# Which engine makes the half-precision exponentials at steps 6 to 15 of an attention

**Trace summary.** One profiled execution on the slowest core, in us unless ns is written; L12 is line 12 of the kernel. 1 busy time (PEld: TensorE's weight loads), 2 busy tenths in 40 slices (PEclk: granted clock), 3 DMA queues, 4 the chain that ended last, 5 costly groups with the idle time before them and its releaser, 6 DMA issues.

```text
span 4234.8 us, 76027 instructions
## 1 busy us (share of the span) xinstructions
PE 3804.9 (90%) x26064; PEld 2277.8 (54%) x26064; DVE 3471.1 (82%) x5739; ACT 2912.1 (69%) x5917; POOL 1320.9 (31%) x1072
## 2 busy tenths in 40 slices
PE   5998989989898998989999898998989899898974
PEld 1655646556464655646455464655646465564653
DVE  5888979798897878979788897979879788897972
ACT  3867758586785867768586785857768586775842
POOL 1022415233151422405242141523405142241426
PEclk9999999999999999999999999999999999999986
DMA  5110303012030300302021030200203021020001
GB/s 96 24 24 11 55 16 61 23 34 49 6 64 16 60 24 15 61 10 55 20 38 37 5 56 14 54 20 11 53 9 54 14 43 26 4 51 14 19 22 30
DMA packets 175287, 137.65 MB, mean 33 GB/s; under 512 B 78463, under 2 KB 153675, under 8 KB 174920
## 3 DMA queue, kind: packets, MB, share of 16 engines
q0 software_dynamic: 44560, 79.86, 10.7%
q1 hardware_dynamic: 129830, 52.75, 5.1%
q10 hardware_dynamic: 530, 0.18, 0.0%
HBM read 91.45 MB, written 60.40 MB: 36 GB/s over the span
## 4 chain that ended last, share of the span: by engine, by line
PE 56%; DVE 25%; ACT 9%; issue 8%; POOL 1%; DMA 1%; DVEq 0%; POOLq 0%; ACTq 0%
PE ps L740 17%; PE ps L712 15%; DVE att L1431 6%; PE ps L589 5%; DVE att L1429 4%; PE ps L603 4%; PE ps L689 4%; PE ps L677 3%; ACT att L1011 2%; DVE flat L1163 2%; PE ps L769 2%; PE ps L618 2%; ACT th L903 2%; ACT att L1008 2%; PE ps L797 2%
## 5 line engine op out<-in xcount | busy, mean ns | idle before, releaser
L1431 DVE TENSOR_TENSOR att<-att 128x785 f16<-128x785 f32 x1600 | 1552.1, 977 | 151.7 <-ACT att L1011 89.0
L1011 ACT ACTIVATE att<-ps 128x785 f32<-128x785 f32 x1600 | 1328.7, 832 | 171.1 <-PE ps L712 125.7
L740 PE MATMUL ps<-att,v 128*128 128x393 f16 (+1 forms) x6400 | 1340.3, 332 | 67.5 <-DVE att L1431 33.4
L712 PE MATMUL ps<-kA 128*128 128x393 f16 (+1 forms) x3200 | 1058.8, 331 | 26.1 <-ACT att L1011 19.2
L712 PE MATMUL ps<-kB,kA 128*128 128x393 f16 (+1 forms) x3200 | 1057.6, 330 | 0.0
L551 POOL DMA_INDIRECT out_dram<-fo,fidx x560 | 679.4, 1213 | 1093.6 <-DVE fo L1477 841.3
L740 PEld LDWEIGHTS ps<-att,v 128*128 128x128 f16 x6400 | 601.8, 98 | 578.0 <-DVE att L1431 92.8
L539 POOL DMA_INDIRECT expert_records<-rec,slot x400 | 485.9, 1215 | 1212.0 <-DVE slot L1334 1095.0
L1429 DVE CAST att<-att 128x785 f16<-128x785 f32 x1008 | 590.9, 586 | 94.3 <-ACT att L1011 53.3
L1008 ACT ACTIVATE att<-ps 128x785 f16<-128x785 f32 x592 | 493.7, 834 | 141.0 <-PE ps L712 133.3
L903 ACT ACTIVATE th<-ps,b2c 128x784 f32<-128x784 f32 x320 | 286.8, 912 | 267.9 <-PE ps L604 146.1
(11 more groups left out here) (190 smaller groups left out, 3646.1 us busy)
## 6 DMA issues: line engine op xcount, KB each, us to landing
frec<-expert_records SPq DMA_DIRECT2D x70, 528.0 KB, 3.8
xpa<-in_x_dram POOLq DMA_DIRECT2D x32, 784.0 KB
xpb<-in_x_dram POOLq DMA_DIRECT2D x32, 784.0 KB
out_dram<-rec SPq DMA_DIRECT2D x16, 768.0 KB
out_dram<-fo,fidx POOLq DMA_INDIRECT x560
expert_records<-rec,slot POOLq DMA_INDIRECT x400
expert_records<-fillrec POOLq DMA_DIRECT2D x1, 2112.0 KB, 15.4
att<-in_L_ffn_w_dram SPq DMA_DIRECT2D x2, 512.0 KB
```

Source lines behind the costliest of these rows:

```text
L712: last = nc.tensor.matmul(dst, kA[:, P * m:P * m + P], keys[:, u * UQ + off:u * UQ + off + n], start=keys is kA, stop=keys is kB)
L740: last = nc.tensor.matmul(dst, v3[:, m, 0:2 * D], part[:, k % HR, off:off + n], start=m == 0 and part is eh, stop=m == NT - 1 and part is el)
L1011: nc.scalar.activation(e32[:, g % ER, :], pair(2 * (g % 2)), ACT.Exp, scale=float(D) ** -0.5, accum_out=rs[:, m, u:u + 1]).then_inc(s_exp, 1)
L1431: nc.vector.tensor_tensor(el[:, g % HR, :], e32[:, g % ER, :], eh[:, g % HR, :], ALU.subtract).then_inc(s_el, 1)
```

**Old kernel.**

| what | value |
|---|---|
| median of 3 runs | 4240.88 us (4240.38 to 4243.77) |
| profiled execution | 4236.56 us, span 4234.8 us |
| mean granted TensorE clock | 0.958 |
| TensorE (PE) busy | 3804.9 us, 90% |
| VectorE (DVE) busy | 3471.1 us, 82% |
| ScalarE (ACT) busy | 2912.1 us, 69% |
| L1008, second exponential | x592, 493.7 us, 834 ns each |
| L1429, cast on VectorE | x1008, 590.9 us, 586 ns each |

**Computes.**

```python
def _L0_attn_ref(inputs):
    d_k = jnp.asarray(inputs.shape[-1], dtype=inputs.dtype)
    scores = jnp.einsum('bnd,bmd->bnm', inputs, inputs) / jnp.sqrt(d_k)
    weights = jax.nn.softmax(scores, axis=-1)
    context = jnp.einsum('bnm,bmd->bnd', weights, inputs)
    return context
...
h = h + _L0_attn_ref(_layernorm(h, axis=-1))
h = h + _L0_ffn_ref(_layernorm(h, axis=-1), ...)
```

**Change tried.**

`twice(g)` holds for steps 0 to 5 instead of 0 to 15, and as before for every fourth step after. So at steps 6, 7, 8, 10, 11, 12, 14 and 15 the high part is cast by VectorE, ahead of the subtraction.

```diff
     def twice(g):
-        return g < 16 or g % 4 == 1
+        return g < 6 or g % 4 == 1
```

**Effect.** Change in run time: +0.53%.

The kernel with the change took 4262.16 us (median of 5 runs, 4260.7 to 4266.18), the kernel before 4240.38 us beside it (median of 5, 4237.74 to 4243.77). The ratio is 1.0053, with a 95% interval from 1.0039 to 1.0066: slower by about 22 us. The forecast was 4250 us, with a range up to 4262 us; the time lies just outside it. The profiled execution has a span of 4260.4 us, against 4234.8 us.

A forecast was written before the change was run, and what follows sets the result against it. ScalarE was taken to limit steps 6 to 15, with VectorE taking over after the change; 0.6 to 0.8 us lost in each of 15 attentions and a little won in the first made about 9 us: 4250 us, between 4235 and 4262.

The forecast's parts named there:

- where VectorE takes over: From the exponential of step 11, VectorE has casts, subtractions and routing pieces of steps 12 to 15, about 10 us without gap.
- ScalarE's saved exponentials bring little: Steps 6 to 15: 8 exponentials fewer save ScalarE 5.8 us an attention, of which little can be got back.
- the cast of step 16 comes late: VectorE at step 16: the cast would start near 1395.0 us instead of 1394.00, and TensorE's products follow with hardly any slack.
- The first attention, without routing pieces: The first of 16 attentions: a little would be won there.
- 1384.9 us for the exponential of step 11: ScalarE at step 11: its exponential was expected some 0.5 us earlier, at 1384.9 us.
- The exponentials saved only make that good: Steps 6 and 7: casts bring the low parts 1.2 us later, and ScalarE's saved exponentials only make up for that.
- 0.6 to 0.8 us lost in each: Each of the 15 attentions with routing pieces was to lose 0.6 to 0.8 us.
- The way to the other side: Strongest case for a gain: VectorE's delay absorbed, TensorE's win kept, about 4233 us; faster by over 0.2% had chance 0.19.
- the rings and the lag of three steps: Within the case for a gain: the ring of four and the three-step lag absorb VectorE's delay.
- half a microsecond of TensorE's: From about step 11 TensorE's 1.34 us a step would limit, against 1.44 us, winning at most half a microsecond.

**Why the prediction was right in direction and wrong in size.**

**The main cause.** VectorE reaches the half-precision parts of step 16 late in each of the 15 attentions that carry routing pieces, TensorE's products wait for it there, and nothing behind gives the delay back: they come 1.63 us later, 24.9 us over the 15 attentions in the profiled execution, against 22 us measured in time. The delay has two parts. 0.94 us arise from step 11 to 16, where VectorE has no gaps left and now needs 10.08 us instead of 9.15. 0.69 us are there at the subtraction of step 11 already, because the casts of steps 6 and 7 stand in VectorE's queue ahead of the low parts (the fp16 remainders of the normed tokens, L1201) that TensorE must transpose for the next keys: TensorE waits longer, and in 9 of the 15 attentions it does the work behind that wait at a granted clock of 0.5. With casts at steps 10 to 15 alone the kernel took 4251.65 us, 11.9 more than the kernel before beside it (4239.76); with casts at steps 6 and 7 alone 4249.94 us, 10.2 more. With all eight casts and the low parts put ahead of step 7's it took 4238.81 us, no different from before. With all eight casts and 8 matmuls in TensorE's wait, whose results nothing reads, that half clock was gone and the kernel took 4251.76 us.

**Direction, and where VectorE takes over: right.** The prediction said that ScalarE's saved exponentials bring little, that the cast of step 16 comes late because casts, subtractions and routing pieces follow each other without a gap, and that TensorE waits for it. It put that cast about 1.0 us later; in attentions at full clock it is 1.1 us later, and TensorE's wait at step 16 is 1.17 us. The first attention, without routing pieces, gained 0.9 us, as was thought. The prediction's 1384.9 us for the exponential of step 11, half a microsecond early, fits that exponential's end (1385.35 us in the kernel before) and not its start (1384.53).

A subtraction takes 977 ns for 785 elements and a cast 569 ns. The Trainium skill, "VectorE: DVE Perf Modes", in its section on the TRN2 errata, gives (N + 151) / 0.96 ns for an fp32 addition of two tensors, from which 975 ns can be estimated for 785 elements; the trace agrees, with 977 ns for a subtraction of an fp16 from an fp32 tensor.

**"The exponentials saved only make that good": wrong, and the largest miss.** The prediction saw the low parts come 1.2 us later (1.1 us were measured) and took the delay for paid, with the exponential of step 11 about 0.5 us earlier. That holds in the 6 attentions whose clock stayed full: the exponential starts 23.9 to 24.1 us after step 0, against 24.36 us on average before. Over all 15 it starts at 24.42 us, 0.06 us later. The two exponentials saved at steps 6 and 7, some 1.4 us of ScalarE's time, went mostly into its wait for VectorE's norm (L1153) ahead of the high parts, 1.67 us on average instead of 0.68. In the other 9 TensorE's wait for the low parts, 2.7 to 3.4 us instead of 1.2 to 2.2, was followed by a stretch at a granted clock of 0.5, in which the transposes, scores and products around step 10 took up to 4.01 us instead of the 2.84 us of the 6, and the subtraction of step 11 came 1.0 us late on average (26.33 us after step 0, against 25.30). The prediction read the length of the wait and not the clock behind it. With 8 matmuls put into that wait and everything else as in the change, the time was 4251.76 us: the clock behind the wait costs 10.4 us, most of the distance between the forecast of 4250 and the measured 4262. With 12 matmuls the half clock was gone too and the 15 attentions took 11.3 us less, but the time stayed at 4261.84 us, as other stretches took longer; so the price inside the attentions is shown twice, and in the time once.

The Trainium skill, "TensorE: Matmul & The Clock Gate", Part 1, names two levels of the clock, 1.2 and 2.4 GHz. The trace agrees: matmuls of 393 columns start 0.32 us apart in the slow stretch and 0.17 us in the fast one.

**"0.6 to 0.8 us lost in each": too small even at full clock.** The prediction put VectorE 1.0 us late and counted 0.6 to 0.8 us of that as lost in each attention; where the rest would be made up it did not say. Nothing was made up. The shift of TensorE's products was 1.63 us at step 16 and 1.66 us at step 98, and with 8 matmuls in the wait it was 0.95 us at step 16 and 0.97 at step 98. So what is lost by step 16 stays lost.

**The way to the other side** was that the rings and the lag of three steps absorb the delay and half a microsecond of TensorE's stays won. TensorE did make up part of it, its scores being 0.78 us late at step 11 and 0.18 at step 17; its wait for VectorE ahead of the products of step 16 took that back. With the low parts placed one step earlier the two sides cancel, at 4238.81 us, and no gain is left either.

**What to carry to other kernels.**

Where work moves to an engine that runs one queue in order, look first at what stands behind the new instructions in that queue: here two casts of 0.57 us held up one short operation that another engine waited for, and one step earlier in the queue was worth 23 us in the changed kernel (4262.16 to 4238.81); in the kernel before it was not tried. Busy shares (82% and 69%) and the sum of the idle time, 5 us in these steps, did not show it. When a change lengthens a wait of TensorE, price the clock behind the wait too, by looking at how long the same matmuls take after the longer waits that the trace already has.

**What was not expected of the hardware.**

The half clock behind the wait is not there every time: the same program had it in 9 of 15 attentions after waits of 2.7 to 3.4 us, and none in the other 6 after waits of 3.4 us; with casts at 6 and 7 alone in 4, with casts at 6 to 11 in 14, and in none where the wait was at most 2.2 us or partly filled with matmuls. Nor did the time follow the count: with casts at 6 to 11 the kernel took 4245.05 us, only 5.3 more than the kernel before beside it, and why is open. And 12 matmuls in the wait took the half clock away as 8 did, but the time was 4261.84 us against 4251.76 us; in the profiled executions 5.8 us of that lie behind the last attention (173.9 against 168.0 us), where the clock was granted at half for 116 us instead of 102. Why 12 bring that on was not found.
